# Queries, keys, then values, with half of the values between the groups of a local attention

## The diff under test

The queries and keys are one loop of 32 halves, and the norms of a half are issued one half later. The values are cut into 32 units of 128 tokens by 512 columns (8 heads). Units 0 to 15 follow the keys; units 16 to 31 each stand between the scores of a group and the product with the values of the group before it, in the first 16 groups. The weights of the second half are loaded over the projection weights when those are done with. The semaphore between the stages is gone; each engine waits for what it needs. The fills with ones move from VectorE to GpSimd, in two parts, the mask has a tile of its own and is one band, broadcast, and the tiles that hold the result of the local attention change places.

```diff
+def values_tensor(te, K, u):
+    i, hf = u % 16, u // 16
+    w = m["wgu0"] if hf else m["A3"]
+    o = K.PS[:, value_place(u):value_place(u) + 512]
...
+    te.matmul(o, m["ones64b"][:], m["bvh"][:, hf * 512:(hf + 1) * 512], start=True, stop=False)
+    for dc in range(8):
+        ins = te.matmul(o, m["xn_fm"][:, dc * T + i * 128:dc * T + (i + 1) * 128],
+                        w[:, dc * 512:(dc + 1) * 512], start=False, stop=(dc == 7))
+    ins.then_inc(S["p_v"], 1)
...
 def proj_tensor(te, K):
...
-    heads(0)
...
-    for i in range(NT):
...
-    heads(16)
+    for n in range(32):
+        half(n)
+        if n >= 3:
+            norms(n - 3)
+        if n >= 1:
+            rotate(n - 1)
+    norms(29)
+    rotate(31)
+    norms(30)
...
+    for u in range(16):
+        if u == 1:
+            norms(31)
...
+        values_tensor(te, K, u)
...
 def win_gpsimd(gp, K):
+    gp.wait_ge(S["p_v"], 16)
+    gp.memset(bass.AP(K.m["A3"], 64, [[9216, 128], [192, 48], [1, 64]]), 1.0).then_inc(
+        S["g_ones"], 1)
     for p in range(8):
+        if p == 2:
+            gp.wait_ge(S["p_v"], 32)
+            gp.memset(bass.AP(K.m["xn_fm"], 64, [[XW, 128], [192, 80], [1, 64]]),
+                      1.0).then_inc(S["g_ones"], 1)
...
 def win_tensor(te, K):
...
-    te.wait_ge(S["phase"], 3)
+    te.wait_ge(S["v_rope"], 32)
     scores(0)
     for n in range(NG):
         if n + 1 < NG:
             scores(n + 1)
+        if n < 16:
+            values_tensor(te, K, 16 + n)
         values(n)
...
 def win_vector(v, K):
...
-    v.wait_ge(S["phase"], 3)
+    v.wait_ge(S["v_rope"], 32)
+    for k in range(3):
+        ins = v.memset(m[f"pw{k}"][:], 0.0)
+    ins.then_inc(S["v_mark"], 1)
     v.wait_ge(S["d_wm"], 16)
-    for k in range(3):
-        v.memset(m[f"pw{k}"][:], 0.0)
-    v.memset(bass.AP(m["xn_fm"], 64, [[XW, 128], [192, 80], [1, 64]]), 1.0)
-    v.memset(bass.AP(m["A3"], 64, [[9216, 128], [192, 48], [1, 64]]), 1.0).then_inc(
-        S["v_mark"], 1)
     mask(0)
     for n in range(NG):
         if n + 1 < NG:
             mask(n + 1)
+        if n < 16 and n % 2 == 0:
+            values_vector(v, K, 16 + n)
         normalize(n)
```

More of the change, by code:

```diff
@@ L41 @@
           "oh": 8, "msk": 9, "bias_v": 10, "bias_d": 11, "ones_v": 12, "bound": 13,
-          "diag": 14, "negb1": 15, "ones_a": 16, "consts2": 17}
+          "diag": 14, "negb1": 15, "clear": 16, "consts2": 17}
 P_MARK = {"prob": 1, "logits": 2, "choice": 3, "bound": 4}
@@ L169, in host_l1_consts @@
     band = ((qry >= key) & (qry - key <= 15)).astype(BF16NP)
-    c["c_wmask"] = np.ascontiguousarray(np.tile(band, (1, 6)))
+    c["c_wmask"] = band
     c["c_cmask"] = np.triu(np.ones((128, 128), np.float32)).astype(BF16NP)
@@ L261, in plan_memory @@
         tile(f"rw{i}", (128, 6), F32)
+    tile("wmask", (128, 144), BF16)
     K.free_to(mark)
@@ L1528, in proj_gpsimd, with value_place, value_rows, values_vector @@
         load_wp(gp, K, n)
[L1529 to L1533, removed]
+    gp.dma_start(out=K.m["A3"][:, 0:4096], in_=K.H["l1_wv"][0]).then_inc(S["d_wv"], 16)
+    for oc in range(14):
         gp.wait_ge(S["p_h"], 2 * oc + 2)
         load_wp(gp, K, oc + 2)
+    gp.wait_ge(S["p_h"], 32)
+    gp.wait_ge(S["v_rope"], 32)
+    gp.dma_start(out=K.m["wgu0"][:], in_=K.H["l1_wv"][1]).then_inc(S["d_wv"], 16)
+def value_place(u):
+    return u % 4 * 512 if u < 16 else 3072 + u % 2 * 512
+def value_rows(K, u):
+    return bass.AP(K.m["RV"], u % 16 * 1040 + u // 16 * 520,
+                   [[NT * 1040, 128], [65, 8], [1, 64]])
+def values_tensor(te, K, u):
+    m, S = K.m, K.S
+    i, hf = u % 16, u // 16
+    w = m["wgu0"] if hf else m["A3"]
+    o = K.PS[:, value_place(u):value_place(u) + 512]
+    if i == 0:
+        te.wait_ge(S["d_wv"], 16 * (hf + 1))
+    if hf and i < 2:
+        te.wait_ge(S["v_mark"], V_MARK["negb1"])
+    elif u >= 2:
+        te.wait_ge(S["a_v" if u % 2 else "v_v"], u // 2 if hf else max(u // 2 - 1, 0))
+    te.matmul(o, m["ones64b"][:], m["bvh"][:, hf * 512:(hf + 1) * 512], start=True, stop=False)
[3 more added lines that the diff above has]
+    ins.then_inc(S["p_v"], 1)
+def values_vector(v, K, u):
+    v.wait_ge(K.S["p_v"], u + 1)
+    v.tensor_copy(value_rows(K, u), K.PS[:, value_place(u):value_place(u) + 512].rearrange(
+        "p (h d) -> p h d", d=64)).then_inc(K.S["v_v"], 1)
+def values_scalar(a, K, u):
+    a.wait_ge(K.S["p_v"], u + 1)
+    a.activation(value_rows(K, u), K.PS[:, value_place(u):value_place(u) + 512].rearrange(
+        "p (h d) -> p h d", d=64), AF.Identity, bias=0.0, scale=1.0).then_inc(K.S["a_v"], 1)
 def proj_tensor(te, K):
@@ L1546, in half @@
             te.wait_ge(S[f"d_wp{oc % 2}"], 16 * (oc // 2 + 1))
-        if n in (16, 17):
-            te.wait_ge(S["a_v" if n % 2 else "v_v"], 8)
-        elif n >= 2:
+        if n >= 2:
             te.wait_ge(S["a_z"], n - 1)
@@ L1577, in norms @@
         ins.then_inc(S["p_nm"], 1)
[L1579 to L1588, removed]
     te.wait_ge(S["d_l1c"], 16 * 9)
@@ L1592, in proj_tensor @@
     te.wait_ge(S["a_sil"], 16)
-    heads(0)
-    te.wait_ge(S["d_wv"], 32)
-    te.wait_ge(S["v_mark"], V_MARK["bias_d"])
-    for i in range(NT):
[L1597 to L1610, removed]
-    heads(16)
-    te.wait_ge(S["v_mark"], V_MARK["diag"])
-    te.matmul(PS[:, 3072:3088], m["ones16"][:], m["dg16"][:], start=True, stop=True).then_inc(
-        S["p_mark"], 1)
+    for n in range(32):
[7 more added lines that the diff above has]
+    norms(30)
+    te.wait_ge(S["v_mark"], V_MARK["bias_d"])
+    te.wait_ge(S["a_z"], 32)
+    for u in range(16):
+        if u == 1:
+            norms(31)
+        if u == 8:
+            te.wait_ge(S["v_mark"], V_MARK["diag"])
+            te.matmul(PS[:, 3072:3088], m["ones16"][:], m["dg16"][:], start=True,
+                      stop=True).then_inc(S["p_mark"], 1)
+        values_tensor(te, K, u)
 def proj_vector(v, K):
@@ L1668, in proj_vector @@
     v.tensor_tensor(nm[:, 2:3], nm[:, 0:1], nm[:, 1:2], ALU.mult).then_inc(S["v_mark"], 1)
[L1669 to L1673, removed]
+    v.wait_ge(S["v_mark"], V_MARK["ones_v"])
+    for u in range(0, 16, 2):
+        if u == 2:
+            v.wait_ge(S["a_be"], 1)
+            v.tensor_scalar(out=m["dg16"][:], in0=m["eye16"][:], scalar1=nm[:, 4:5],
+                            scalar2=-1.0, op0=ALU.mult, op1=ALU.mult).then_inc(
+                                S["v_mark"], 1)
+        if u == 6:
+            v.wait_ge(S["p_mark"], P_MARK["bound"])
+            v.tensor_copy(m["negb1"][:], PS[:, 3072:3088]).then_inc(S["v_mark"], 1)
+        values_vector(v, K, u)
 def proj_scalar(a, K):
@@ L1694, in rotated @@
                      scale=1.0).then_inc(S["a_sqr"], 1)
[L1696 to L1701, removed]
     a.wait_ge(S["d_l1c"], 16 * 9)
     a.wait_ge(S["v_int"], 32)
[L1705 to L1712, removed]
+    for n in range(32):
+        half(n)
+        if n >= 1:
+            rotated(n - 1)
+    rotated(31)
     a.wait_ge(S["v_mark"], V_MARK["bound"])
@@ L1717, in proj_scalar @@
         S["a_be"], 1)
+    for u in range(1, 16, 2):
+        values_scalar(a, K, u)
 WIN_SEMS = ("d_wm", "d_af0", "d_af1", "p_s", "p_pv", "a_e", "v_m", "v_n",
-            "g_af")
+            "g_ones", "g_af")
 GROUPS = ((0, 6), (6, 12), (12, 16))
@@ L1728, in a3 @@
 def a3(K, p, o):
-    if p < 5:
-        return K.m["xn_fm"], p * 3072 + o, XW
-    return K.m["A3"], (p - 5) * 3072 + o, 9216
+    if p < 3:
+        return K.m["A3"], p * 3072 + o, 9216
+    return K.m["xn_fm"], (p - 3) * 3072 + o, XW
 def win_sync(sp, K):
     m, S = K.m, K.S
-    sp.dma_start(out=m["xn_fm"][:, 15360:15360 + 864], in_=K.H["c_wmask"][:, :]).then_inc(
-        S["d_wm"], 16)
+    sp.wait_ge(S["v_rope"], 32)
+    sp.dma_start(out=m["wmask"][:], in_=K.H["c_wmask"][:, :]).then_inc(S["d_wm"], 16)
     for p in range(8):
@@ L1744, in win_sync @@
                 m["RQ"][:, a:a + 1024].rearrange("p (i q) -> p i q", q=128),
-                raw_half(K, hf).rearrange("p (i q) -> p i q", q=128)).then_inc(
+                m[f"sqr{hf}"][:].rearrange("p (i q) -> p i q", q=128)).then_inc(
                     S[f"d_af{hf}"], 16)
@@ L1750, in win_gpsimd @@
     S = K.S
+    gp.wait_ge(S["p_v"], 16)
+    gp.memset(bass.AP(K.m["A3"], 64, [[9216, 128], [192, 48], [1, 64]]), 1.0).then_inc(
+        S["g_ones"], 1)
     for p in range(8):
         ten, o, w = a3(K, p, 0)
+        if p == 2:
+            gp.wait_ge(S["p_v"], 32)
+            gp.memset(bass.AP(K.m["xn_fm"], 64, [[XW, 128], [192, 80], [1, 64]]),
+                      1.0).then_inc(S["g_ones"], 1)
+            for n in (16, 17):
+                load_wp(gp, K, n)
         gp.wait_ge(S["v_n"], 6 * p + 6)
@@ L1759, in win_gpsimd @@
                 ins = gp.tensor_copy(
-                    bass.AP(K.m["wgu0"], 2048 + hf * 1024 + r * 64,
-                            [[4096, 128], [128, 8], [1, 64]]),
+                    bass.AP(K.m[f"sqr{hf}"], r * 64, [[1024, 128], [128, 8], [1, 64]]),
```

(18 more changed lines are left out.)

## The program it belongs to

```python
qkv = hidden_states @ Wqkv.T + bqkv
q, k, v = split in heads
q, k = rotary embedding of the first 16 of 64 dimensions
scores = q . k over the last 16 positions, * 64 ** -0.5, -inf outside
A = softmax(scores) @ v_win
...
qa, ka = A_hidden @ Wqa.T + bqa, A_hidden @ Wka.T + bka
out = softmax(causal(qa @ ka.T * 64 ** -0.5)) @ A
return out @ Wd.T + bd
```

## Where the time went without the edit

| what | us |
|---|---|
| time, median of 3 runs | 2295.74 |
| the profiled execution's own time | 2295.98 |
| its span (slowest of 8 cores) | 2293.9 |
| TensorE busy in the span | 1631.1 |
| VectorE busy in the span | 1362.8 |
| ScalarE busy in the span | 1248.1 |
| values, from the span's start | 1447 to 1518 |
| keys | 1518 to 1619 |
| bound, mask and fills | 1619 to 1641 |
| local attention | 1641 to 1733 |

### Its profile

The page is one execution under the profiler, slowest core; times in us unless marked ns, Lnnn a source line. Parts: engine busy times, 40 slices in busy tenths (PEclk is TensorE's granted clock), DMA queues, the critical chain, the costliest instruction groups (busy, mean ns, idle before and its releaser), DMA issues.

```text
span 2293.9 us, 24959 instructions; the slowest of 8 cores (2283.0 to 2293.9 us)
## 1 busy us (share of the span) xinstructions
PE 1631.1 (71%) x7314; PEld 650.7 (28%) x7445; DVE 1362.8 (59%) x1789; ACT 1248.1 (54%) x1441; POOL 175.9 (8%) x244
## 2 busy tenths in 40 slices
PE   0066457666666664669999987897387888876786
PEld 0022122222222221234444433233263222321222
DVE  8788589999988888644331026236564434342654
ACT  1474288989878877521111123123254777777783
POOL 1000032333100000000000000000020000000000
PEclk9987777787866777779999999899558999998998
DMA  6453311010131311454541031001121000002233
GB/s 165 107 113 60 51 23 28 14 28 14 28 65 37 61 34 32 113 139 74 92 74 28 1 47 22 5 10 23 18 47 33 10 15 10 15 6 46 74 100 112
DMA packets 103707, 113.34 MB, mean 49 GB/s; under 512 B 80148, under 2 KB 80564, under 8 KB 101496
## 3 DMA queue, kind: packets, MB, share of 16 engines
q1 hardware_dynamic: 91192, 71.05, 12.4%
q0 software_dynamic: 12384, 40.69, 11.2%
HBM read 115.96 MB, written 16.81 MB: 58 GB/s over the span
## 4 chain that ended last, share of the span: by engine, by line
PE 42%; DVE 22%; ACT 17%; issue 15%; DMA 2%; DVEq 1%; ACTq 0%; SPq 0%; POOL 0%; POOLq 0%; another core or an unknown queue 0%
PE PS L1384 10%; PE PS L1400 5%; DVE cs L1084 4%; PE PS L2005 3%; PE PS L2052 3%; PE PS L2027 3%; PE PS L1607 3%; PE PS L992 3%; PE PS L929 2%; ACT wgu L2257 2%; DVE rt L1630 2%; ACT pt L2257 2%; PE PS L941 2%; ACT sqr L1693 1%; DVE frac L1061 1%
## 5 line engine op out<-in xcount | busy, mean ns | idle before, releaser
L1384 PE MATMUL PS<-xn_fm,wgu 128*128 128x512 bf16 x1003 | 221.1, 380 | 1.3 <-issue 0.2
L971 PE MATMUL PS<-sq,bones 128*128 128x512 bf16 x254 | 94.6, 511 | 123.8 <-ACT sq L1236 123.3
L929 PE MATMUL PS<-xn_fm,wz 128*128 128x512 bf16 x499 | 131.3, 418 | 27.8 <-SPq L2310 24.7
L1084 DVE TENSOR_TENSOR_SCAN cs<-vr,carr 128x1024 bf16<-128x1024 bf16 x64 | 147.5, 2336 | 0.0
L2257 ACT ACTIVATE wgu<-PS,negb 128x1024 bf16<-128x1024 f32 (+2 forms) x128 | 122.4, 986 | 44.6 <-PE PS L2027 44.5
L1084 DVE TENSOR_TENSOR_SCAN cs<-vr 128x1024 bf16<-128x1024 bf16 x64 | 143.5, 2274 | 0.0
L2257 ACT ACTIVATE pt<-PS,negb 128x1024 bf16<-128x1024 f32 (+2 forms) x128 | 121.4, 978 | 38.2 <-PE PS L2027 38.2
L1480 ACT ACTIVATE rl<-PS 128x1024 bf16<-128x1024 f32 x32 | 32.8, 1025 | 199.0 <-PE PS L1384 199.0
L1384 PEld LDWEIGHTS PS<-xn_fm,wgu 128*128 128x128 bf16 x1024 | 100.5, 98 | 121.6 <-issue 1.8
L2005 PE MATMUL PS<-RQ,wgu 128*128 128x512 bf16 x500 | 127.2, 397 | 9.3 <-DVE RV L2201 8.4
L1236 ACT ACTIVATE sq<-cs 128x1024 bf16<-128x1024 bf16 x128 | 127.7, 1045 | 5.4 <-DVE cs L1084 4.9
(11 more groups left out here) (303 smaller groups left out, 3285.2 us busy)
## 6 DMA issues: line engine op xcount, KB each, us to landing
wz<-l_wz POOLq DMA_DIRECT2D x32, 384.0 KB, 5.3
xt<-x SPq DMA_DIRECT2D x8, 1024.0 KB, 7.0
wgu<-l_wgu POOLq DMA_DIRECT2D x8, 1024.0 KB, 11.7
wgu<-l_wproj POOLq DMA_DIRECT2D x32, 256.0 KB, 3.9
RQ<-x SPq DMA_DIRECT2D x16, 512.0 KB, 5.0
out<-RQ SPq DMA_DIRECT2D x16, 512.0 KB, 3.7
xres<-x SPq DMA_DIRECT2D x10, 512.0 KB, 4.7
x<-sgt SPq DMA_DIRECT2D x10, 512.0 KB, 2.6
```

Source lines behind the costliest of these rows:

```text
L929: ins = te.matmul(P[:, s * 512:(s + 1) * 512], wz[:, dc * 128:(dc + 1) * 128], m["xn_fm"][:, a:a + 512], start=(dc == 0), stop=(dc == 7))
L971: ins = te.matmul(PM[:, x * 512:(x + 1) * 512], m["bones"][:], m[f"sq{r}{k}"][:, x * 512:(x + 1) * 512], start=False, stop=(mm == 3 and r ...
L1084: v.tensor_tensor_scan(m[f"cs{r}{s % 2}"][:], vr[:], vr[:], init, ALU.add, ALU.bypass).then_inc(S[f"v_scan{r}"], 1)
L1384: ins = te.matmul(PS[:, bb + f * 512:bb + (f + 1) * 512], w[:, dc * 512 + f * 128:dc * 512 + (f + 1) * 128], X[:, dc * T + tt * 512:dc * T ...
```

## Expected

The prediction took the query and key projection as bound by a ring through TensorE's wait for squares, not by an engine. 45 + 8 + 16 + 10 - 9 = 70 us, 76 with a tilt, gave 2220 us, range 2190 to 2256.

## Timing with the edit

Change in run time: -4.3%.

The changed kernel takes 2195.4 us (median of 2195.42, 2194.72 and 2196.77 us). The kernel before, measured beside it, took 2294.4 us (2295.74 and 2293.0). The ratio is 0.957, 95% interval 0.9542 to 0.9597: faster by 4.3%, about 99 us. Executions in which one die was disturbed are left out of all times here. The profiled execution took 2195.42 us, with a span of 2193.9 us.

A forecast was written before the change was run, and what follows sets the result against it.

The forecast's parts named there:

- a ring: Query and key projection: TensorE's 1.31 us wait for squares goes, a half falls from 5.90 to 4.5 us, 45 us gained.
- the drain and refill around the values in the middle: Between the query and key loops: draining and refilling around the values goes away, about 8 us gained.
- 22 us of bound, mask load and fills: Behind the keys: half the values cover the bound and clearing of tiles but for some 6 us, 16 us gained.
- a middle: Values between the first 16 local attention groups: about 10 us gained, taken between 19 gained and 25 lost.
- a tilt to that clock: Whole sum: leaning to TensorE at 2.4 GHz raises the total gain from 70 to 76 us.
- the forecast's upper branch: First 16 local attention groups: solid values keep TensorE at 2.4 GHz, a group takes about 2.9 us, 19 us gained.
- GpSimd's fills with ones: Fills of ones moved to GpSimd: two normalizations wait for them, 5 us lost.
- the unforeseen: Elsewhere in the kernel, place not named: 4 us lost.
- a new ring near 5.9 us: Query and key halves: the shorter ring meets another wait, 16 us gained overall; with slow values, about 2305 us.
- groups at half the clock throughout: Values between the first 16 local attention groups run at 0.50 throughout: 25 us lost; with the other wait, about 2305 us.

## Looking back

### Why the prediction was right, and where it was short

The forecast was 2220 us, 76 us less, in a range of 2190 to 2256; 2195.4 us lies in it, near the low end. The direction and the main cause were right; the gain was 99 us, 23 more than forecast. Below, “the stretch” is the time from the first matmul of the projections to the first of the second projections (median of eight cores: 390.7 us before, 296.5 after).

**The main cause: the norms one half later.** The forecast said that each of 32 halves of queries and keys was bound by a ring (rotation, VectorE's sine and cosine, ScalarE's squares, norms, next rotation), since TensorE stood 1.31 us for the squares before it went on, and that TensorE's own work would set 4.5 us for a half in place of 5.90, 45 us in all. The half now takes 4.52 us. With the later norms alone in the kernel before, the time fell from 2290.2 to 2247.33 us; with the norms taken early again in the changed kernel, it rose from 2195.4 to 2238.46 us. Both are 43 us, in two surroundings that share little else; in the stretch, which is read inside one execution, they are 43.9 and 41.9. It is the largest single part, though less than half of the 99 us.

**One loop in place of two.** The forecast gave 8 us for the drain and refill around the values in the middle. In the kernel before, 16 halves of 5.90 us make 94.4 us, and the queries took 101.9 us from their first matmul (1345.9) to the first of the values (1447.8): 7.5 us more. The single loop has this once instead of twice. No run isolates it.

**The first values behind the keys.** The forecast was 16 us: 22 us of bound, mask load and fills, less 6 that would still lie open. Only 2.5 us lie open, so 19.5 us were gained. With that half of the values moved in front of the queries, the changed kernel took 2203.78 us, 8 us more; in the stretch it is 6.5 us more in the median of the cores and 9.8 on the slowest, where the clock also rose later. That is about what TensorE's work covers of the bound and the zero fills. The rest, 10 to 13 us, is mostly the mask's load (2.63 us by its row) and the fills with ones (4.33 and 2.62 us by theirs), which that run too has off the path: the load goes out earlier, into a tile of its own, and GpSimd fills while others work. This rest is reckoned from rows; no run takes it alone.

**The second half of the values between the groups: the term that was mis-sized.** The forecast reckoned both ways, 19 us gained if TensorE keeps 2.4 GHz and 25 us lost at 1.2 GHz. It then took what it called a middle, 10 us gained (the midpoint is 3 us lost; 10 is what a chance of 0.8 for the higher clock gives), and added 6 to the whole sum as a tilt to that clock. The trace decides for the higher clock: the granted clock is 1.00 in the 45 us of the groups with values, against 0.50 in the local attention before, a value unit's eight matmuls take 1.90 us, and six of the groups' own score matmuls take 0.55 us (the row at 1539.07) where they took 0.90 (at 1645.34 before). A group with its value unit takes 2.8 us (fifteen rounds from 1524.48 to 1566.75); the forecast had 2.9. With all values put ahead of the local attention, the changed kernel took 2217.85 and 2218.51 us, 23 us more, 22.0 in the stretch. Some 2 us of that are a longer wait for the zero fills (4.59 us against 2.5), so the placement is worth about 20 us, as the forecast's upper branch had it; the value between the branches stood for neither. The Trainium skill, page "TensorE: Matmul & The Clock Gate", section "What's actually happening", says that the throttled clock is the default and that activity releases it; the trace agrees so far, with 0.50 and 1.00 for the same groups, without and with values between them, but it also shows work that did not release it: 24.15 us of matmuls in 30 us ran at 0.50.

**The losses that did not come.** The forecast took off 5 us for GpSimd's fills with ones and 4 for the unforeseen. The first fill ended at 1525.36, its reader began at 1529.57; the second ran from 1568.77 for 4.37 us, and the division that needs it began at 1574.53. Neither was waited for.

Added up, 43.9 + 7.5 + 19.5 + 22.0 is 92.9 us, against 94.2 in the stretch; the second of these terms, and the greater part of the third, are reckoned from rows and not shown by a run. The 5 us that are left of 99 lie outside the stretch. There the cores of one execution differ by up to 11 us (2283.0 to 2293.9 in the kernel before), mostly in when the projections begin: at 1345.9 us on the slowest core of the kernel before, at 1339.1 in the median of its cores, at 1337.9 in that of the changed kernel. What follows the stretch is 3.4 us shorter in the median. Neither was traced to a cause.

**The way it could have gone wrong.** The forecast named a new ring near 5.9 us and groups at half the clock throughout, about 2305 us. Neither came: a half takes what TensorE's own work takes (4.52 us, with VectorE busy 3.4, from 110.06 us in 32 halves), and the clock stayed up. The reasons given for the first held. For the second the forecast had no row that decided between the two clocks, so that the better branch came out was in part luck.

### What to carry to other kernels

When an engine that has work stands in every round for a result that its own work of that round started, take that result a round later; the room is the difference between the round and the busiest engine's own work, here 5.90 against 4.5 us. Read the granted clock of a stretch before costing work that moves into it: here 512-column matmuls put between groups of short ones ran at 1.00, and the groups' own score matmuls went from 0.90 to 0.55 us. Where an estimate has two branches, find what decides between them instead of forecasting the middle.

### What was not expected

A TensorE that the profile shows as busy may still be held at half its clock. With all values put ahead of it, the local attention had 24.15 us of matmuls in a stretch of 30 us and stayed at 0.50. The clock had fallen from 1.00 within the 28 us before (mean 0.54), where TensorE had also paused 4.59 us for the zero fills. In the changed kernel no pause of that length stands behind the last value unit, only waits of 0.91, 0.39 and 1.25 us:

```profile
1571.20 0.19 PE L1828 MATMUL PS<-RV,pw 128*128 128x65 bf16 x1 [0.91 <-DVE pw L1856]
...
1574.58 0.19 PE L1828 MATMUL PS<-RV,pw 128*128 128x65 bf16 x1 [1.25 <-DVE pw L1856]
```

The clock fell all the same, with a mean of 0.62 in the first 32 us and 0.50 in the 33 after. Which of these waits, or whether the short matmuls alone, brought it down is open.

The rise took its time as well. With the first values in front of the queries, 8 us of little work stood behind the keys; on the slowest core the next 13 us stayed at 0.50, and there the eight matmuls of a value unit took 3.60 us in place of 1.90:

```profile
1529.49 3.60 PE L1566 MATMUL PS<-wgu,xn_fm 128*128 128x512 bf16 x8
...
1536.38 3.60 PE L1566 MATMUL PS<-wgu,xn_fm 128*128 128x512 bf16 x8
...
1541.32 1.90 PE L1566 MATMUL PS<-wgu,xn_fm 128*128 128x512 bf16 x8
```

Between the second row and the third the clock rises. On six of the eight cores it rose sooner (0.67 to 0.76 in the same 13 us). The changed kernel has the same fall, for one value unit: behind the waits of the last halves the unit at 1485.31 took 3.60 us, the next 1.90.

GpSimd filled the same tile of 3072 strided elements in 2.66 us that VectorE had filled in 2.62 us.
